# A decoder's cross attention: the output projection from fp32 products to three products of 16-bit parts

**Profiler page.** One profiled execution on the slowest core, in us unless ns is written; L12 is line 12 of the kernel. 1 busy time (PEld: TensorE's weight loads), 2 busy tenths in 40 slices (PEclk: granted clock), 3 DMA queues, 4 the chain that ended last, 5 costly groups with the idle time before them and its releaser, 6 DMA issues. The chain is left out here.

```text
span 2699.6 us, 43627 instructions
## 1 busy us (share of the span) xinstructions
PE 2322.4 (86%) x15622; PEld 1231.7 (46%) x15622; DVE 1824.3 (68%) x2539; ACT 1154.9 (43%) x2422; POOL 1232.7 (46%) x695
## 2 busy tenths in 40 slices
PE   2688899996999889799999598889799999772778
PEld 2354344444555456344445354446344445341444
DVE  5665777764666767777774666657777775458665
ACT  2346445453444433255455244433245455333443
POOL 4350578783000445278788000654268788124410
PEclk9978899997999879799999699979799999885879
DMA  3012000001221011000000122011000000101011
GB/s 70 16 37 74 1 2 1 1 1 40 62 60 41 20 44 62 7 1 2 1 2 1 46 63 58 10 59 61 9 1 1 1 1 1 46 23 25 14 36 47
DMA packets 70410, 71.03 MB, mean 26 GB/s; under 512 B 34134, under 2 KB 51634, under 8 KB 69782
## 3 DMA queue, kind: packets, MB, share of 16 engines
q1 hardware_dynamic: 70238, 68.73, 8.9%
HBM read 65.86 MB, written 2.69 MB: 25 GB/s over the span
## 5 line engine op out<-in xcount | busy, mean ns | idle before, releaser
L1324 ACT ACTIVATE L_xattn_pr<-banks 128x400 f32<-128x400 f32 x1056 | 475.2, 501 | 551.6 <-PE banks L1236 542.0
L1353 DVE TENSOR_REDUCE L_xattn_top<-banks 128x4 f32<-128x1928 f32 x210 | 443.1, 2110 | 200.5 <-PE banks L1195 200.5
L1183 POOL TENSOR_TENSOR L_xattn_total_w<-L_xattn_total_w,L_xattn_pr 128x800 f32<-128x800 f32 x288 | 542.7, 1884 | 59.1 <-ACT L_xattn_pr L1324 38.4
L1248 PE MATMUL banks<-L_xattn_pr,kv_tok 128*64 128x400 f32 x2112 | 445.5, 501 | 0.4
L1236 PE MATMUL banks<-L_xattn_q_hh,kv_hl 128*64 128x400 f16 x2112 | 362.8, 340 | 2.8 <-ACT L_xattn_pr L1324 2.8
L1236 PE MATMUL banks<-L_xattn_q_l,kv_h 128*64 128x400 f16 x2112 | 357.6, 335 | 0.0
L414 POOL MEMSET L_attn_v<- 100x4096 f32 x3 | 10.5, 3514 | 482.0 <-POOLq L120 482.0
L1236 PEld LDWEIGHTS banks<-L_xattn_q_hh,kv_hl 128*64 128x64 f16 x2112 | 117.4, 108 | 237.9 <-ACT L_xattn_pr L1324 145.2
L1630 PE MATMUL banks<-L_ffn_src_h,L_ffn_gu_h 128*128 128x400 f16 x584 | 197.5, 338 | 14.5 <-DVE L_ffn_src_l L1779 14.4
L1630 PE MATMUL banks<-L_ffn_src_l,L_ffn_gu_h 128*128 128x400 f16 x584 | 197.2, 338 | 0.0
L1630 PE MATMUL banks<-L_ffn_src_h,L_ffn_gu_l 128*128 128x400 f16 x584 | 197.1, 337 | 0.0
(11 more groups left out here) (277 smaller groups left out, 4492.2 us busy)
## 6 DMA issues: line engine op xcount, KB each, us to landing
L_ffn_gu<-in_L_ffn_gu SPq DMA_DIRECT2D x73, 256.0 KB, 2.6
L_xattn_raw<-in_L_xattn_raw SPq DMA_DIRECT2D x32, 384.0 KB, 2.9
L_ffn_dn<-in_L_ffn_dn SPq DMA_DIRECT2D x65, 128.0 KB, 2.0
L_xattn_raw<-in_L_xattn_raw SPq DMA_DIRECT2D x16, 288.0 KB, 2.7
L_xattn_rkr<-in_L_xattn_rkr SPq DMA_DIRECT2D x48, 64.0 KB, 3.0
ctx_raw<-in_ctx SPq DMA_DIRECT2D x8, 352.0 KB
L_xattn_kct<-in_L_xattn_kct SPq DMA_DIRECT2D x16, 96.0 KB, 2.7
L_attn_wo<-in_L_attn_wo SPq DMA_DIRECT2D x4, 256.0 KB, 4.2
```

The lines of the kernel that those rows point to most:

```text
L1183: pool.tensor_tensor(to, to, weights_of(LT * v + t), ALU.add).then_inc(sums, 1)
L1248: ins = pe.matmul(k.banks[DL * c:DL * (c + 1), PV, 0:NT], values, weights[:, c * NT:(c + 1) * NT], start=t == 0, stop=t == LT - 1)
L1324: act.activation(weights_of(u)[0:m, c * NT:(c + 1) * NT], k.banks[0:m, c, 0:NT], ACT.Exp)\
L1353: dve.tensor_reduce(top3[:, 4 * p:4 * p + n], k.banks[:, TOPS:TOPS + n, 0:TOP], X, ALU.max)\
```

**Old kernel.**

| what | value |
|---|---|
| median of 3 runs | 2699.3 us (2697.12 to 2705.83) |
| the profiled execution | 2701.35 us, span 2699.6 us |
| TensorE (PE) busy | 2322.4 us, 86% of the span |
| VectorE (DVE) busy | 1824.3 us, 68% |
| GpSimd (POOL) busy | 1232.7 us, 46% |
| ScalarE (ACT) busy | 1154.9 us, 43% |
| granted TensorE clock, mean | 0.909 of full speed |
| output projection, PE records | 95.4 us busy, x384 (mean 402 ns) |
| stretch 1105 to 1500 us (second cross attention) | PE busy 364.04 of 395 us |
| stretch 980 to 1105 us (its query stage) | PE busy 122.92 of 125 us |

**Task.**

```python
q_big = einsum('bshk,hkq->bshq', (hidden_q @ Wq.T).reshape(B, S, H, K), w_kc_q)
q_big = _apply_rope(q_big, sin_q, cos_q)
kv_r = _apply_rope(kv_c, sin_k, cos_k)
q_r = einsum('bshq,hqr->bhsr', q_big, W_qr)
k_r = einsum('bld,hdr->bhlr', kv_r, W_kr)
attn = softmax(einsum('bhsr,bhlr->bhsl', q_r, k_r), axis=-1)
ctx_c = einsum('bhsl,bld->bhsd', attn, kv_r)
ctx_lat = einsum('bhsd,hkd->bhsk', ctx_c, w_kc_kv)
out = ctx_lat.transpose(0, 2, 1, 3).reshape(B, S, H * K) @ Wo.T
```

**Modification.** The normalised sums and `wvo` are each split into a high 16-bit part and the 16-bit remainder, and the projection adds three products per head pair: high x high, low x high, high x low. ScalarE writes the high part of `wvo` (scaled by 256) where it copied it before, and VectorE the low part, in the query stage. In cross attention ScalarE casts the high part of `att` after the exponentials of step 9 (second half of the batch before) and of step 21 (first half), and GpSimd subtracts for the low part; in the last batch ScalarE and VectorE do this chunk by chunk. The projection moves from step 11 to step 12, its addition from step 13 to step 14, and that addition takes the scale out.

```diff
+
+
+    def low_wvo(self, dve, h):
+
+        k, row = self.k, slice(DL * (h % 2), DL * (h % 2 + 1))
+        dve.wait_ge(self.sem["copied"], h + 1)
+        dve.scalar_tensor_tensor(k.wvo_l[row, h // 2, :], k.banks[row, 2, 0:D], W_SCALE, k.wvo_h[row, h // 2, :],
+                                 ALU.mult, ALU.subtract).then_inc(self.sem["wvo_low"], 1)
...
+                    if h >= 2:
+                        pe.wait_ge(sem["wvo_low"], h - 1)
...
-                    act.copy(k.wvo[row, h // 2, :], k.banks[row, 2, 0:D]).then_inc(sem["copied"], 1)
+                    act.activation(k.wvo_h[row, h // 2, :], k.banks[row, 2, 0:D], ACT.Copy, scale=W_SCALE).then_inc(sem["copied"], 1)
...
                 dve.memset(k.q_hh[:, :, Q:], 0.0).then_inc(sem["padded"], 1)
+                q.low_wvo(dve, 0)
+                q.low_wvo(dve, 1)
...
                 low_w(0)
+                q.low_wvo(dve, 2)
                 for s in range(H + 2):
...
+                    if s + 3 < H:
+                        q.low_wvo(dve, s + 3)
                     if s + 1 < H:
                         low_w(s + 1)
...
+                    if h >= 2:
+                        pe.wait_ge(sem["wvo_low"], h - 1)
...
-                    act.copy(k.wvo[row, h // 2, :], k.banks[row, 2, 0:D]).then_inc(sem["copied"], 1)
+                    act.activation(k.wvo_h[row, h // 2, :], k.banks[row, 2, 0:D], ACT.Copy, scale=W_SCALE).then_inc(sem["copied"], 1)
...
+                q.low_wvo(dve, 0)
+                q.low_wvo(dve, 1)
...
+                        q.low_wvo(dve, h + 2)
...
-TURN, OUTPUT = 18, 11
+TURN, OUTPUT = 18, 12
+HIGH_OF_LAST, HIGH_OF_FIRST = 9, 21
 SUM_OF_LAST, SUM_OF_FIRST = 3, 16
...
+                def low_att(v):
+
+                    pool.wait_ge(sem["att_high"], v + 1)
+                    if v >= 2:
+                        pool.wait_ge(sem["out"], v // 2)
+                    pool.tensor_tensor(att_l[:, v % 2, :], att[:, v % 2, :], att_h[:, v % 2, :], ALU.subtract)\
+                        .then_inc(sem["att_low"], 1)
+
                 for v in range(2 * B):
                     for n in range(ADDS):
                         gather(v, n)
+                        if v >= 2 and v % 2 == 0 and n == 0:
+                            low_att(v - 2)
+                        if v >= 2 and v % 2 == 0 and n == 4:
+                            low_att(v - 1)
+                low_att(2 * B - 2)
...
-                def output(b, half):
-
-                    for n in range(PAIRS // 2 * half, PAIRS // 2 * (half + 1)):
-                        if b == B - 1 and half:
-                            pe.wait_ge(sem["normed"], 2 * b + 1 + n % CHUNKS + 1)
-                        elif n % CHUNKS == 0:
-                            pe.wait_ge(sem["normed"], 2 * b + (2 if b < B - 1 else 1))
-                        ins = pe.matmul(k.banks[0:S, SUMS if b < B - 1 else TOPS, 0:D], att[:, n // 4, (n % 4) * S:(n % 4 + 1) * S],
-                                        k.wvo[:, n, :], start=n == 0, stop=n == PAIRS - 1)
-                    if half:
-                        ins.then_inc(sem["out"], 1)
+                def output(b):
+
+                    for n in range(PAIRS):
+                        if b < B - 1 and n == 0:
+                            pe.wait_ge(sem["att_low"], 2 * b + 2)
+                        elif b == B - 1 and n < CHUNKS:
+                            pe.wait_ge(sem["att_low"], 2 * b + 1)
+                        elif b == B - 1:
+                            pe.wait_ge(sem["chunk_low"], n % CHUNKS + 1)
+                        at = (slice(0, P), n // 4, slice((n % 4) * S, (n % 4 + 1) * S))
+                        parts = ((att_h, k.wvo_h), (att_l, k.wvo_h), (att_h, k.wvo_l))
+                        for part, (o, w) in enumerate(parts):
+                            ins = pe.matmul(k.banks[0:S, SUMS if b < B - 1 else TOPS, 0:D], o[at], w[:, n, :],
+                                            start=n == 0 and part == 0, stop=n == PAIRS - 1 and part == 2)
+                    ins.then_inc(sem["out"], 1)
...
                         if s == OUTPUT and b >= 1:
-                            output(b - 1, 0)
-                            output(b - 1, 1)
+                            output(b - 1)
...
-                output(B - 1, 0)
                 total(B - 1, 1)
-                output(B - 1, 1)
+                output(B - 1)
...
+                def high_att(v):
+
+                    act.wait_ge(sem["normed"], v + 1)
+                    if v >= 2:
+                        act.wait_ge(sem["out"], v // 2)
+                    act.copy(att_h[:, v % 2, :], att[:, v % 2, :]).then_inc(sem["att_high"], 1)
+
+                def high_chunk(c):
+
+                    act.wait_ge(sem["normed"], 2 * B + c)
+                    if c == 0:
+                        act.wait_ge(sem["out"], B - 1)
+                    at = slice(c * NT // CHUNKS, (c + 1) * NT // CHUNKS)
+                    act.copy(att_h[:, 1, at], att[:, 1, at]).then_inc(sem["att_high"], 1)
...
@@ -1336,7 +1389,13 @@
                         exponentials(u)
                     if u % LT == 0 and u >= LT:
                         empty(u // LT - 1)
+                    if u >= STEPS and u % STEPS == HIGH_OF_LAST:
+                        high_att(2 * (u // STEPS) - 1)
+                    if u % STEPS == HIGH_OF_FIRST:
+                        high_att(2 * (u // STEPS))
                 empty(2 * B - 1)
+                for c in range(CHUNKS):
+                    high_chunk(c)
...
                     if v >= 2:
-                        dve.wait_ge(sem["out"], v // 2)
+                        dve.wait_ge(sem["att_low"], v - 1)
...
                     dve.wait_ge(sem["out"], b + 1)
-                    dve.tensor_tensor(k.x[:, b, :], k.x[:, b, :], k.banks[0:S, SUMS if b < B - 1 else TOPS, 0:D], ALU.add)\
-                       .then_inc(sem["added"], 1)
+                    dve.scalar_tensor_tensor(k.x[:, b, :], k.banks[0:S, SUMS if b < B - 1 else TOPS, 0:D], OUT_SCALE, k.x[:, b, :],
+                                             ALU.mult, ALU.add).then_inc(sem["added"], 1)
+
+                def low_chunk(c):
+
+                    dve.wait_ge(sem["att_high"], 2 * B + c)
+                    at = slice(c * NT // CHUNKS, (c + 1) * NT // CHUNKS)
+                    dve.tensor_tensor(att_l[:, 1, at], att[:, 1, at], att_h[:, 1, at], ALU.subtract).then_inc(sem["chunk_low"], 1)
...
-                        if s == 13:
+                        if s == OUTPUT + 2:
                             add_output(b - 1)
...
                 for c in range(CHUNKS):
                     invert(last, c)
                     normalize(last, slice(c * NT // CHUNKS, (c + 1) * NT // CHUNKS))
+                    if c >= 1:
+                        low_chunk(c - 1)
+                low_chunk(CHUNKS - 1)
                 add_output(B - 1)
...
-                k.wvo = inner.enter_context(nc.sbuf_tensor(f"{name}_wvo", [P, PAIRS, D], F32))
+                k.wvo_h = inner.enter_context(nc.sbuf_tensor(f"{name}_wvo_h", [P, PAIRS, D], F16))
+                k.wvo_l = inner.enter_context(nc.sbuf_tensor(f"{name}_wvo_l", [P, PAIRS, D], F16))
...
```

More of the change, by code:

```diff
@@ L658 @@
 QUERY_SEMS = ("loaded0", "loaded1", "loaded2", "loaded3", "tables", "x_high", "x_low", "merged", "copied", "folded", "kept",
-              "combined", "w_high", "w_low", "big", "taken", "rotated", "absorbed", "high", "low", "padded", "blank")
+              "combined", "w_high", "w_low", "wvo_low", "big", "taken", "rotated", "absorbed", "high", "low", "padded", "blank")
 class Queries:
@@ L1113, in cross_attention @@
         att = sb("att", [P, 2, NT])
+        att_h, att_l = sb("att_h", [P, 2, NT], F16), sb("att_l", [P, 2, NT], F16)
         top3 = sb("top3", [P, QT * len(TOP_AT)])
@@ L1118, in cross_attention @@
             "scored", "exped", "weighted", "gathered", "parted", "summed", "raw", "recip", "normed",
-            "tops", "tops_used", "topped", "turned", "shift_high", "shifted", "shift_in", "out", "added", "cleared"))
+            "tops", "tops_used", "topped", "turned", "shift_high", "shifted", "shift_in", "out", "added", "cleared",
+            "att_high", "att_low", "chunk_low"))
         def weights_of(u):
```

**Forecast.** TensorE was taken to set the pace in steady cross attention. The terms summed as 2699 - 21 + 26 + 16 + 4 = 2724 us, given as 2722 because some stall may be shared, range 2688 to 2738.

**Effect.** The edit cost 0.57% of the run time.

| | before | after |
|---|---|---|
| median, 7 runs each | 2697.45 us (2691.61 to 2705.83) | 2714.11 us (2711.03 to 2715.45) |
| ratio, 95% interval | | 1.0057 [1.0043, 1.0071] |
| the profiled execution, its span | 2701.35 us, 2699.6 us | 2712.18 us, 2710.4 us |
| TensorE busy | 2322.4 us | 2294.0 us |
| GpSimd busy | 1232.7 us | 1272.4 us |

What follows compares the result with a forecast made beforehand.

Steps and rivals of the forecast that it cites:

- The projection's gain: Output projection on TensorE in cross attention: 16-bit products save 0.7 to 1.0 us in each of 24 batches, about 21 us.
- The stall of the scores: Step 10: ScalarE's odd-half cast waits for sums, its exponential frees the bank late; TensorE loses 1.2 us in 21 batches, 26 us.
- The stall of the weighing: Around step 22: ScalarE's even-half cast delays both exponentials, so TensorE's weighing waits 0.65 us in 24 batches, 16 us.
- The tail: End of each cross-attention layer: a cast and a subtraction per chunk add some 1.5 us, 4 us in all.
- GpSimd's subtractions: Extra subtractions on GpSimd for the low parts: taken as hidden in idle time, no cost in the sum.
- The weights' split on VectorE: VectorE's 48 weight splits: taken as hidden in idle time, no cost in the sum.
- The way to the other side: Later projection lets VectorE run ahead, neither cast waits, only the gain stays: about 2680 us; faster was given 0.21.

**Why the direction came out right, and which terms did not.**

The prediction was 2722 us, slower, within 2688 to 2738; measured were 2714.1. It had four terms: the projection's gain, a stall of the scores and one of the weighing because ScalarE runs in order, and a longer tail of each layer. The main cause of the slowdown is the two stalls: ScalarE's new casts wait for VectorE's normalised sums, and the exponentials behind them, which TensorE needs, wait with them. With both casts moved one step later in ScalarE's program, and nothing else changed, the kernel took 2684.5 us instead of 2714.1, less than the 2696.7 of the kernel before, measured beside it. So the direction came out for the reason given; the size did only in part, with errors of both signs.

*The projection's gain (forecast 0.7 to 1.0 us a batch, some 21 us): right for a batch, one batch a layer too many.* From its first product to the next products it is 2.75 us, where it was 3.63: 0.88 us. The forecast counted 24 batches, but the last projection of a layer waits for its sums chunk by chunk at the end; 21 batches make 18.5 us. It also took the two records of an fp32 product for two passes of 0.22 us; a 16-bit product of the same 256 columns took 0.11 us, half of that. And ScalarE, said to have nothing to do during the projection, copies for 0.49 us of it, which has no part in the sum. The Trainium skill, page "FP8 and Floating Point Precision", section "TensorE Precision Notes", counts true fp32 as four passes through the array, high by high, high by low, low by high and low by low. The trace agrees: three 16-bit products took 0.76 of the fp32 time, near the 3/4 that are left when one pass of four is left out.

*The stall of the scores (forecast 1.2 us in 21 batches, 26 us): the mechanism right, the count wrong.* The cast of the second half of the heads stood behind the exponentials of step 9 and idled 2.07 us for the normalised sums, and the exponential behind it freed the bank that TensorE's next scores go to 1.20 us late. The step that failed is the "21 batches": it took every batch with a predecessor. The last batch of a layer computes no maxima for a later one, VectorE has its sums ready sooner, and TensorE does not wait there: 18 batches. With this cast alone moved, the steady batch was 1.32 us shorter, so 18 of them make 23.8 us; the tails of the three layers grew by 1.3 us each, the three cross attentions became 21.7 us shorter in the trace, and the kernel took 2696.9 us, 17.2 less than with it in place. The Trainium skill, page "PSUM — Partial Sum Buffer", section "Engine vs sequencer instructions", says: "ScalarE/VectorE/GpSimdE queues are strict FIFO." The trace agrees: in those 2.07 us the exponential behind the cast did not begin.

*The stall of the weighing (forecast 0.65 us in 24 batches, 16 us): the wait right, its price wrong.* The cast of the first half of the heads stood behind the exponentials of step 21, and TensorE waited 14.8 us in 24 batches for the exponentials that it weighs next, 0.62 each, and mostly 0.52. But with this cast alone moved the steady batch was only 0.43 us shorter. In step 23 TensorE waits for VectorE's maxima as it is. With this stall in place the time from that step's weighing to the next products for the maxima is 0.77 us, in the kernel before and with the cast moved 0.94: a later TensorE finds VectorE further on. The failing step is that a wait was counted as time lost, when the next wait on another engine gave some 0.16 of it back; and with the stall gone the tail of each layer was some 1.5 us longer (13.7 us for 12.2), as GpSimd sets its end (next term). Over the three cross attentions this cast is worth 8 to 9 us rather than 16, which the time shows as 1.1 and 5.8 us in two sets of runs.

*The tail (forecast 1.5 us a layer, 4 us): wrong.* From the last weighing to the end of the projection a layer took 12.50 us before and 12.21 after, and 12.44 in a second profile of the changed kernel. From the spreading of the denominators to the end it is longer, 5.95 us before and 6.55 after in the first layer (6.5 and 6.9 as the mean of three): there the chunks' casts and subtractions stand. But what ends a layer is GpSimd. It is still adding up exponentials when TensorE has weighed its last tile, and in the first layer their spreading began 6.01 us after the last weighing had begun in the kernel before, and 5.31 in the one after, since a later last weighing overlaps more of GpSimd's row. In the first layer, GpSimd's row there and TensorE's wait for it, before, after, and with both casts moved:

```profile
622.76 1.89 POOL L1170 TENSOR_TENSOR L_xattn_total_w<-L_xattn_total_w,L_xattn_part 128x800 f32<-128x800 f32 x1 [1.02 <-DVE L_xattn_part L1394]
...
624.72 5.77 POOL L1183 TENSOR_TENSOR L_xattn_total_w<-L_xattn_total_w,L_xattn_pr 128x800 f32<-128x800 f32 x3
...
630.54 0.89 PE L1261 MATMUL banks<-L_xattn_total_w,ones 128*64 128x400 f32 x4 [3.27 <-POOL L_xattn_total_w L1183]
```

```profile
626.06 1.88 POOL L1193 TENSOR_TENSOR L_xattn_total_w<-L_xattn_total_w,L_xattn_part 128x800 f32<-128x800 f32 x1 [0.64 <-DVE L_xattn_part L1453]
...
628.01 5.77 POOL L1206 TENSOR_TENSOR L_xattn_total_w<-L_xattn_total_w,L_xattn_pr 128x800 f32<-128x800 f32 x3
...
633.83 0.89 PE L1297 MATMUL banks<-L_xattn_total_w,ones 128*64 128x400 f32 x4 [4.47 <-POOL L_xattn_total_w L1206]
```

```profile
616.22 1.88 POOL L1193 TENSOR_TENSOR L_xattn_total_w<-L_xattn_total_w,L_xattn_part 128x800 f32<-128x800 f32 x1
...
618.18 5.76 POOL L1206 TENSOR_TENSOR L_xattn_total_w<-L_xattn_total_w,L_xattn_pr 128x800 f32<-128x800 f32 x3
...
623.99 1.60 PE L1297 MATMUL banks<-L_xattn_total_w,ones 128*64 128x400 f32 x4 [6.07 <-POOL L_xattn_total_w L1206]
```

(start us, us, instruction, idle time before it and who ended it.) The longer wait after, 4.47 us for 3.27, is no dearer tail: before, the first half of the projection ran 1.97 us between the last weighing and that wait, and the change has put all of it behind. With both casts moved TensorE comes earlier but GpSimd cannot: in the first layer it works without a gap from 561.99 to 623.94, TensorE waits 6.07 us, and from the last weighing to the end it is 14.16 us. So the batches became shorter by 1.75 us in fifteen cases and 1.46 in three, and the stretch behind them, up to the last weighing, by 0.8 in each layer, 33 us in all; the tails took 1.95 us a layer of it back, and the three cross attentions together became 27.6 us shorter. GpSimd's subtractions were forecast as hidden; in the steady batches they were, with 6 us or more of GpSimd's time idle in each. With the stalls gone two of them, 0.95 us each, lie in the row without a gap that ends a layer. So an estimate of their share of the longer tail is 1.9 us at most; it was not tried apart.

*The weights' split on VectorE, forecast as hidden:* in the query stages no cost clear of the scatter is to be seen. From the first product with the weights to the end of the last query product they took 66.4 us before and 62.1 and 65.0 in two profiles after in the first layer, 131.6 and then 129.4 and 132.2 in the second, 131.2 and then 132.1 and 132.0 in the third.

*The move of the projection by one step* had no price in the sum; alone on the kernel before it made a steady batch 0.11 us longer and left the time at 1.0007 [0.9996, 1.0018].

Together, a steady batch: +1.32 for the scores, +0.43 for the weighing, +0.11 for the move, -0.88 for the projection, which is +0.98; measured 44.51 against 43.51 to 43.54. Three cross attentions came out 18.5 us longer by the traces, and the program 16.7 us by the times. The forecast of 23 (25 by its sum) was too high through the batch count of the first stall, the time returned behind the second, and the tail; the gain counted in three batches too many and the move, which had no price, worked the other way, so that the sum came nearer than its terms.

The way to the other side, that VectorE runs ahead, neither cast waits and the kernel ends at about 2680 us, did not happen by itself: the normalisation began 0.19 us after TensorE's products for the maxima, as it did before. The kernel with both casts one step later comes near to that case, made by hand: the cast of the second half still idled 0.72 us, but TensorE did not wait for it, and the kernel took 2684.5.

**What to carry to other kernels.**

A small job added to an in-order engine holds every job behind it from when its turn comes to when its input is there, plus its own length: here 2.07 us of idle and 0.53 us of cast delayed TensorE by 1.2 us, though ScalarE was busy only 43% of the time. Before adding one, find when its input is ready and which job behind it frees the critical engine's buffer; with both casts one step further down the program TensorE no longer waited for them, and 0.57% slower became 0.45% faster. And count a stall by the change in the period of the loop, not by the wait itself: the next wait may return part of it, and the first and last turns of the loop wait for others.

**What the runs showed of the hardware.**

- The three products of 16-bit parts follow one another every 0.11 us, 256 columns each, with a fresh weight load of 0.12 us for each that is hidden behind the product before. In the last projection of the first layer, right after TensorE's 4.47 us of idle, the same products stand twice as far apart (634.98 to 635.19). The granted clock is 0.50 from 634.80 to 636.50, where it was 1.00 from 349.00 to 352.50: 1.2 GHz against 2.4.

```profile
634.74 0.45 PE L1313 MATMUL banks<-L_xattn_wvo_h,L_xattn_att_h 128*100 128x256 f16 x1
...
634.98 0.42 PE L1313 MATMUL banks<-L_xattn_wvo_h,L_xattn_att_l 128*100 128x256 f16 x1
635.19 0.42 PE L1313 MATMUL banks<-L_xattn_wvo_l,L_xattn_att_h 128*100 128x256 f16 x1
```

- The program outside the three cross attentions was 1545 to 1554 us long from one profile to the next, a spread of half the effect that was measured. Part of it is the granted clock. In the second self attention, whose products are the same (x576), before and after (stretch, us, busy us of PE, PEld, DVE, ACT and POOL, granted clock, share of DMA, GB/s):

```profile
887.00:974.00 87.00, 75.71 (x576) 43.34 (x576) 60.65 (x106) 36.77 (x60) 41.05 (x33) 0.89 0.05 13
```

```profile
892.00:975.00 83.00, 71.56 (x576) 40.66 (x576) 60.65 (x106) 36.53 (x60) 40.87 (x33) 0.95 0.05 14
```

From its first product to the end of its last this attention takes 80.1 us before, with 0.89 as the mean granted clock of the window shown, and 76.6 after, with 0.95; in the first the clock fell while its products still ran, in the second only when they had ended. Why it fell earlier these runs do not show. A change of 10 us in one stage is read from that stage's length, not from one profile's span.
